# A folding stage whose three bias products are made as rows in three column tiles, then spread or turned by products with ones

## The chip, the cores and the metric

One Trainium2 chip, one core in use. The metric is the device time of one execution in microseconds (us); smaller is better. The engines are TensorE (PE, with its weight loads listed apart as PEld), VectorE (DVE), ScalarE (ACT), GpSimd (POOL) and SyncE (SP).

## The reference

One decoder layer on x (2048 x 256): self-attention with 16 heads, a cross-attention over a context of 1601 rows, and a feed-forward product with three-valued weights. The part that this case is about stands in front of the cross-attention. Cut to it:

```python
Q = q @ Wq.T + bq            # q is the normalised x; Wq is 1024 x 256
K = k @ Wk.T + bk            # k = v = the context
V = v @ Wv.T + bv
e = jnp.einsum('bsd,btd->bst', Q, K) / jnp.sqrt(jnp.float32(d_k))
e = jnp.where(mask == 0, MASK_FILL, e)
a = jax.nn.softmax(e, axis=-1)
y = jnp.einsum('bst,btd->bsd', a, V)
return y @ Wo.T + bo
```

The kernel never forms Q, K or V of width 1024. It first folds the weights: `w_qk` = Wq^T Wk and `w_vo` = Wv^T Wo^T, both 256 x 256. Of the biases three folded products of length 256 are left, each a sum over 1024 = 8 chunks of 128:

- bk with Wq, and bk with bq as a 257th number. It shifts all scores of a query alike, and is needed only for the masked ones: VectorE multiplies each normalised row with it (`row_w`, the same on all 128 partitions).
- bv with Wo^T, which together with bo is added to every row of x (`row_b`, the same on all partitions).
- bq with Wk, which is added to each folded query (`bias_c`, one number for each partition, in two columns).

## The kernel before, in words

The kernel has three stages with a barrier of all engines between them: `self_attention`, `fold` and `cross`. Only `fold` changes. It takes the attention output `attn` in four blocks of 512 rows: TensorE turns a block (step `turn`), multiplies it with `wo` (`output`), VectorE adds the result to x and normalises it, TensorE turns the normalised block (`norm`) and multiplies it with `w_qk` (`query`). Between these steps lie the weight products, called jobs, and the first products of the context with `w_vo` (`value`). One written list, `ORDER`, sets the order on TensorE and on ScalarE; VectorE and GpSimd follow a loop of their own over the four blocks.

The jobs before: job 0 makes `row_w` by 8 products whose stationary operand is one column of bk repeated 128 times, so that the sum appears on all partitions at once; job 1 makes `row_b` in the same way from bv; jobs 2 and 3 make `w_qk`; jobs 4 and 5 make `w_vo`; job 6 makes `bias_c`, by 16 products with 128 x 128 weights and one moving column. All operands are float32, and each such product stands in the trace as two weight loads and two matmuls. Two banks of PSUM, `w_bank[0]` and `w_bank[1]`, take the jobs in turn. VectorE copies `row_w`, adds block 0 to x (`add(0)`), makes `row_b`, and then starts `norm(0)`; from there it runs `norm` and `add` in turn. ScalarE copies the results of jobs 2 to 6.

Step `norm(tb)` of TensorE waits for the normalised rows `xn` of VectorE, step `output(tb)` for `add(tb-1)` of VectorE, and step `value` for `add(3)`.

Of the kernel before, what the change touches and what calls it, by code (L numbers as in the profile page):

```python
# [20 lines left out]
ALU = mybir.AluOpType  # L21
ACT = mybir.ActivationFunctionType
# [3 lines left out]
P = 128  # L26
# [764 lines left out]
def fold(nc, ctx, io, keep, psum):  # L791
# [4 lines left out]
    def sb(name, shape, dt=F32):  # L796
        return ctx.enter_context(nc.sbuf_tensor(name, shape, dt))

    def sem(name):
        return ctx.enter_context(nc.semaphore(name))  # L800
# [11 lines left out]
    w_vo, ones = keep["w_vo"], keep["ones"]  # L812
    row_w = sb("row_w", [P, E + 1])
    row_b = sb("row_b", [P, E])
    ffn_w = sb("ffn_w", [P, EC, E])
    abs_sum = sb("abs_sum", [P, 1])
    limit = sb("limit", [P, 2])
# [37 lines left out]
    w_ready = sem("w_ready")  # L855
    w_copied = sem("w_copied")
    row_done = sem("row_done")
    tern_step = sem("tern_step")
    abs_ready = sem("abs_ready")
    abs_everywhere = sem("abs_everywhere")  # L860
# [7 lines left out]

    ORDER = [("turn", 0), ("job", 0), ("output", 0), ("job", 1), ("turn", 1), ("job", 2), ("output", 1),
             ("norm", 0), ("turn", 2), ("job", 3), ("output", 2), ("norm", 1), ("turn", 3), ("job", 4),  # L870
             ("output", 3), ("norm", 2), ("job", 5), ("job", 6), ("query", 0), ("sum", 0), ("value", 0),
             ("norm", 3), ("value", 1), ("query", 1), ("value", 2), ("query", 2), ("value", 3), ("query", 3)]
    in_n = [step for step in ORDER if step[0] in ("norm", "query")]

    with nc.Block() as block:  # L875
# [42 lines left out]
        def _(dve):  # L918
# [40 lines left out]
            for c in range(EC):  # L959
                dve.wait_ge(ctx_high, c + 1)  # L960
                nc.vector.tensor_tensor(ctx_parts[1][:, c, 0:S2], ctx_t[:, c, :], ctx_parts[0][:, c, 0:S2].bitcast(F32),
                                        ALU.subtract).then_inc(ctx_low, 1)
            dve.wait_ge(w_ready, 1)
            nc.vector.tensor_copy(row_w[:, :], w_bank[0][:, 0:E + 1]).then_inc(row_done, 1)
            add(0)

            dve.wait_ge(w_ready, 2)
            dve.wait_ge(b_o_loaded, 16)
            nc.vector.tensor_tensor(row_b[:, :], w_bank[1][:, 0:E], b_o[:, :], ALU.add).then_inc(row_done, 1)
            dve.wait_ge(row_done, 1)  # L970
            norm(0)
            with dve.Fori(1, NB) as tb:
# [22 lines left out]
        def _(act):  # L995
            def take(n):

                act.wait_ge(w_ready, n + 1)
                bank = w_bank[n % 2]
                dst = {2: w_qk[:, 0, :], 3: w_qk[:, 1, :], 4: w_vo[:, 0, :], 5: w_vo[:, 1, :], 6: bias_c[:, :]}[n]  # L1000
                last = nc.scalar.activation(dst, bank[:, 0:EC if n == 6 else E], ACT.Copy)
                last.then_inc(w_copied, 1)

            def turn_attn(tb):

# [10 lines left out]
            def query(tb):  # L1016

                act.wait_ge(n_ready, in_n.index(("query", tb)) * EC + EC)
                act.wait_ge(w_copied, 5)
                for c in range(EC):  # L1020
                    nc.scalar.activation(x2_t[:, c, tb, :], n_bank[c], ACT.Identity,
                                         bias=bias_c[:, c:c + 1]).then_inc(n_copied, 1)
                if tb == 0:
                    act.wait_ge(n_copied, in_n.index(("query", 0)) * EC + EC)
                    for h in range(2):
                        nc.scalar.activation(qc_parts[0][:, h, :, :], x2_t[:, :, 0, h * P:(h + 1) * P],
                                             ACT.Copy).then_inc(qc_high, 1)
# [7 lines left out]
            for c in range(EC):  # L1035
                nc.scalar.activation(ctx_parts[0][:, c, 0:S2], ctx_t[:, c, :], ACT.Copy).then_inc(ctx_high, 1)
            steps = {"turn": turn_attn, "norm": turn_norm, "query": query, "value": value,
                     "job": lambda n: take(n) if n >= 2 else None,
                     "output": lambda tb: None, "sum": lambda n: None}
            for what, n in ORDER:  # L1040
                steps[what](n)
# [2 lines left out]
        def _(pe):  # L1044
            def product(out, left, right, chunks):
                for e in range(chunks):
                    last = nc.tensor.matmul(out, left(e), right(e), start=e == 0, stop=e == chunks - 1)  # L1047
                return last

            def job(n):  # L1050
                if n >= 4:

                    pe.wait_ge(w_copied, n - 3)
                elif n >= 2:
                    pe.wait_ge(row_done, n - 1)
                bank, c = w_bank[n % 2], n % 2
                if n == 0:

                    last = product(bank[:, 0:E + 1], lambda e: b_k[:, e:e + 1].to_broadcast([P, P]),
                                   lambda e: cw_q[:, e, :], HC)  # L1060
                elif n == 1:
                    last = product(bank[:, 0:E], lambda e: b_v[:, e:e + 1].to_broadcast([P, P]),
                                   lambda e: cw_o[e], HC)
                elif n < 4:
                    last = product(bank[:, 0:E], lambda e: cw_q[:, e, c * P:(c + 1) * P],
                                   lambda e: cw_k[:, e, :], HC)
                elif n < 6:
                    last = product(bank[:, 0:E], lambda e: cw_v[:, e, c * P:(c + 1) * P],
                                   lambda e: cw_o[e], HC)
                else:  # L1070

                    for c in range(EC):
                        last = product(bank[:, c:c + 1], lambda e: cw_k[:, e, c * P:(c + 1) * P],
                                       lambda e: cw_q[:, e, E:E + 1], HC)
                last.then_inc(w_ready, 1)

            def turn(tb):
# [646 lines left out]
```

## Time and profile before

| what | us |
|---|---|
| median of 3 runs | 806.59 (806.47 to 808.57) |
| span of the profiled execution, first to last instruction | 803.3 |
| stage `self_attention` in it | 0 to 532.7 |
| stage `fold` | 532.7 to 605.7 |
| stage `cross` | 605.7 to 803.3 |

Of the profiled execution only the span is listed; the median of the runs shown is 3.3 us longer, which is the difference between the two ways of taking the time together with what lies around the span. TensorE's granted clock is written as a share of 2.4 GHz: 1.00 is 2.4 GHz and 0.50 is 1.2 GHz. A start time is counted from the span's first instruction. The modelled end of a matmul lies later than the start of the next one, so what a stretch of matmuls costs is read from its start to the start of what follows it.

### The profile page before, as it was taken

The numbers are of one execution on the slowest core, as the hardware profiler recorded it, in microseconds if no ns is written. First come the engines' busy times: TensorE is split into PE (matmuls) and PEld (weight loads), VectorE is DVE, ScalarE is ACT, GpSimd is POOL, SyncE is SP. The second block draws the span as 40 slices with busy tenths as digits, with TensorE's granted clock in tenths as the row PEclk, the third lists the DMA queues.
The fourth block names the chain that finished last, engine by engine and source line by source line (L and its number), as shares of the span: only waits on it lengthen the run. The fifth ranks groups of instructions, "written<-read, shape, count | busy, mean of one in ns | idle before, by whom it ended". The sixth has DMA issues, their size and how long they took to land. (4 is left out here: it accounts for less than half of the span.)

```text
span 803.3 us, 12189 instructions
## 1 busy us (share of the span) xinstructions
PE 745.3 (93%) x4329; PEld 397.5 (49%) x4329; DVE 619.4 (77%) x1107; ACT 427.0 (53%) x879; POOL 150.2 (19%) x171
## 2 busy tenths in 40 slices
PE   8874797999999999999999997989999999999997
PEld 5431232333223333223333332258767999999986
DVE  4899687888998889999888863036754788888886
ACT  1552363676567776656777775951233333333353
POOL 2564000000000000000000000002314455555520
PEclk9986698899999999999999998999999999999999
DMA  7797331020000000000090000030001222222103
GB/s 207 197 284 214 65 106 40 2 67 27 27 2 1 1 2 1 1 1 1 5 301 1 1 1 2 1 112 4 1 1 42 83 82 82 82 82 82 41 1 105
DMA packets 27152, 47.32 MB, mean 59 GB/s; under 512 B 6112, under 2 KB 23008, under 8 KB 26336
## 3 DMA queue, kind: packets, MB, share of 16 engines
q1 hardware_dynamic: 25184, 43.94, 18.3%
q10 hardware_dynamic: 1920, 2.75, 1.2%
q8 instruction: 29, 0.48, 0.3%
q14 instruction: 19, 0.16, 0.1%
HBM read 38.16 MB, written 8.39 MB: 58 GB/s over the span
## 5 line engine op out<-in xcount | busy, mean ns | idle before, releaser
L496 DVE TENSOR_REDUCE part_max<-psum 128x1 f32<-128x512 f32 (+3 forms) x560 | 341.5, 669 | 54.8 <-PE psum L682 49.7
L601 ACT ACTIVATE probs<-psum 128x512 f32<-128x512 f32 (+3 forms) x640 | 293.7, 540 | 155.2 <-PE psum L707 154.2
L682 PE MATMUL psum<-k_stack,q_stack 96*128 96x512 bf16 (+4 forms) x640 | 214.8, 364 | 18.6 <-DVE psum L482 11.3
L707 PE MATMUL psum<-q_stack,k_stack 98*128 98x512 bf16 (+4 forms) x640 | 202.3, 357 | 13.2 <-DMA q_stack<-shift 11.5
L719 PE MATMUL psum<-probs,v_all 128*17 128x512 f32 (+3 forms) x1280 | 149.3, 539 | 0.3
L682 PEld LDWEIGHTS psum<-k_stack,q_stack 96*128 96x128 bf16 (+1 forms) x640 | 60.1, 99 | 171.6 <-DVE part_max L496 121.1
L707 PEld LDWEIGHTS psum<-q_stack,k_stack 98*128 98x128 bf16 (+1 forms) x640 | 60.9, 99 | 94.4 <-ACT probs L601 39.2
L890 POOL MEMSET eps<- 128x4 f32 x1 | 0.1, 102 | 459.2 <-POOLq L283 459.2
L1503 PE MATMUL psum<-ctx_part,qc_part 128*128 128x402 f32 x384 | 77.2, 350 | 1.8 <-PEq L875 1.8
L1579 PE MATMUL psum<-v_parts,p_part 128*128 128x512 f32 (+3 forms) x416 | 77.3, 342 | 0.0
L1503 PEld LDWEIGHTS psum<-ctx_part,qc_part 128*128 128x128 f32 x384 | 69.6, 189 | 3.3 <-issue 2.6
L1579 PEld LDWEIGHTS psum<-v_parts,p_part 128*128 128x128 f32 (+1 forms) x416 | 63.8, 188 | 9.5
L1455 ACT ACTIVATE e<-e,neg 128x1601 f32<-128x1601 f32 x16 | 26.2, 1638 | 67.0 <-DVE neg L1330 62.5
L1297 POOL TENSOR_TENSOR e<-zeros_s,row_fill 128x1608 f32<-128x1608 f32 x16 | 45.8, 2866 | 30.9 <-PE psum L1549 30.9
L1381 DVE TENSOR_TENSOR p_part<-psum,p_part 128x512 fp32r<-128x512 f32 x64 | 34.7, 585 | 20.9 <-ACT p_part L1465 20.6
L1465 ACT ACTIVATE p_part<-psum 128x512 fp32r<-128x512 f32 x64 | 29.6, 517 | 32.6 <-PE psum L1549 32.6
L719 PEld LDWEIGHTS psum<-probs,v_all 128*17 128x17 f32 x1280 | 21.3, 95 | 49.5 <-ACT probs L601 36.9
L1326 DVE COPY_PREDICATED e<-mask,psum 128x1608 f32<-128x1608 int32 x16 | 32.0, 2000 | 9.4 <-PE psum L1503 8.7
L519 DVE RECIPROCAL rsum<-psum 128x16 f32<-128x16 f32 x16 | 4.1, 254 | 38.0 <-PE psum L693 37.5
L1328 DVE TENSOR_REDUCE neg<-e 128x1 f32<-128x1601 f32 x16 | 29.1, 1821 | 0.6
L1549 PE MATMUL psum<-ident,e 128*128 128x128 f32 (+1 forms) x208 | 28.2, 274 | 1.0 <-DVE p_part L1381 0.7
L1047 PE MATMUL psum<-q_stack 128*128 128x256 f32 (+2 forms) x128 | 26.5, 358 | 0.0
(146 smaller groups left out, 681.0 us busy)
## 6 DMA issues: line engine op xcount, KB each, us to landing
mask<-in_mask SPq DMA_DIRECT2D x16, 800.5 KB, 4.4
pieces<-k_stack SPq DMA_DIRECT2D x24, 256.0 KB, 4.7
q_stack<-pieces SPq DMA_DIRECT2D x24, 256.0 KB, 4.2
k_stack<-pieces SPq DMA_DIRECT2D x24, 256.0 KB, 4.5
x_sb<-in_x SPq DMA_DIRECT2D x4, 512.0 KB, 8.9
out<-x_sb SPq DMA_DIRECT2D x8, 256.0 KB, 2.2
q_stack<-in_ctxT SPq DMA_DIRECT2D x1, 1601.0 KB, 11.0
probs<-in_cos ACTq DMA_DIRECT2D x4, 256.0 KB
```

The lines of the kernel that those rows point to most:

```text
L496: nc.vector.tensor_reduce(part_max[:, h:h + m, r, c:c + 1], src, axis=AX_X, op=ALU.max).then_inc(m_read, 1)
L601: nc.scalar.activation(probs[:, s % 2, h, col:BLK], s_bank[h][:, col:BLK], ACT.Exp, scale=ATTN_SCALE).then_inc(exp_done, 1)
L682: last = nc.tensor.matmul(out, q_stack[b][0:rows, g * G + h, r * P:(r + 1) * P], k_stack[c][0:rows, g * G + h, 0:keys], start=True, stop=True)
L707: nc.tensor.matmul(s_bank[h][:, col:BLK], k_stack[s // TPB][0:rows, g * G + h, (s % TPB) * P:(s % TPB + 1) * P], q_stack[b][0:rows, g * G ...
L719: last = nc.tensor.matmul(o_bank[32 * h:32 * h + VW, col:BLK], v_all[:, s, g * G + h, :], probs[:, s % 2, h, col:BLK], start=s == 0, stop= ...
L1297: nc.gpsimd.tensor_tensor(e[:, h, :], zeros[:, :], value.to_broadcast([P, S2_EVEN]), ALU.add).then_inc(filled, 1)
L1326: nc.vector.copy_predicated(*quarters, e_bank[:, :, 0:QUARTER]).then_inc(e_taken, 1)
L1328: nc.vector.tensor_reduce(neg[:, h:h + 1], e[:, h, 0:S2], axis=AX_X, op=ALU.max).then_inc(max_done, 1)
L1381: nc.vector.tensor_tensor(p_parts[1][0:rows, j:j + m, :].rearrange("p j q -> p (j q)"), t_bank[n % 3][0:rows, 0:m * P], p_parts[0][0:rows, ...
L1465: nc.scalar.activation(p_parts[0][0:rows, j:j + m, :].rearrange("p j q -> p (j q)"), t_bank[n % 3][0:rows, 0:m * P], ACT.Copy).then_inc(p_ ...
L1503: last = nc.tensor.matmul(e_bank[:, n, 0:QUARTER], qc_parts[left][:, h, k, :], ctx_parts[right][:, k, c0:c1], start=(k, left, right) == pr ...
L1579: mm = nc.tensor.matmul(cols, p_parts[part][0:keys, j, :], values, start=j == 0 and part == 0, stop=end and part == 0)
```

## The change

Job 6 goes, and jobs 0 and 1 are written anew. Job 0 now makes all three products, each as a single row: one column of the bias is the stationary operand, and the three rows go to partitions 0, 32 and 64 of `w_bank[0]`, that is, to three column tiles of TensorE's array, in turn for each of the 8 chunks (24 products). ScalarE's `take(0)` copies the three rows into a small tile `rows`. Job 1 spreads two of them over all partitions by a product with a row of ones (one contraction row), and turns the third into two columns by products with a single one (two products of one moving column). VectorE now copies `row_w` and `bias_c` and makes `row_b` in one go after job 1, and `add(0)` comes ahead of them.

```diff
-             ("output", 3), ("norm", 2), ("job", 5), ("job", 6), ("query", 0), ("sum", 0), ("value", 0),
+             ("output", 3), ("norm", 2), ("job", 5), ("query", 0), ("sum", 0), ("value", 0),
...
-            dve.wait_ge(w_ready, 1)
-            nc.vector.tensor_copy(row_w[:, :], w_bank[0][:, 0:E + 1]).then_inc(row_done, 1)
             add(0)
 
             dve.wait_ge(w_ready, 2)
+            nc.vector.tensor_copy(row_w[:, :], w_bank[1][:, 0:E + 1]).then_inc(row_done, 1)
+            nc.vector.tensor_copy(bias_c[:, :], w_bank[1][:, 2 * E - EC:2 * E]).then_inc(bias_copied, 1)
             dve.wait_ge(b_o_loaded, 16)
-            nc.vector.tensor_tensor(row_b[:, :], w_bank[1][:, 0:E], b_o[:, :], ALU.add).then_inc(row_done, 1)
+            nc.vector.tensor_tensor(row_b[:, :], w_bank[0][:, 0:E], b_o[:, :], ALU.add).then_inc(row_done, 1)
...
+                if n == 0:
+                    for row, width in enumerate((E + 1, E, E)):
+                        nc.scalar.activation(rows[:, row, 0:width], w_bank[0][32 * row:32 * row + 1, 0:width],
+                                             ACT.Copy).then_inc(rows_copied, 1)
...
-                act.wait_ge(w_copied, 5)
+                act.wait_ge(bias_copied, 1)
...
-                    pe.wait_ge(row_done, n - 1)
+                    pe.wait_ge(row_done, 2)
+                    pe.wait_ge(bias_copied, 1)
...
-                    last = product(bank[:, 0:E + 1], lambda e: b_k[:, e:e + 1].to_broadcast([P, P]),
-                                   lambda e: cw_q[:, e, :], HC)
+                    for e in range(HC):
+                        for row, left, right in ((0, b_k, cw_q[:, e, :]), (32, b_v, cw_o[e]), (64, None, cw_k[:, e, :])):
+                            one = cw_q[:, e, E:E + 1] if left is None else left[:, e:e + 1]
+                            width = E + 1 if row == 0 else E
+                            last = nc.tensor.matmul(bank[row:row + 1, 0:width], one, right,
+                                                    start=e == 0, stop=e == HC - 1)
                 elif n == 1:
-                    last = product(bank[:, 0:E], lambda e: b_v[:, e:e + 1].to_broadcast([P, P]),
-                                   lambda e: cw_o[e], HC)
+
+                    pe.wait_ge(ones_set, 1)
+                    pe.wait_ge(rows_copied, 3)
+                    nc.tensor.matmul(w_bank[1][:, 0:E + 1], ones[0:1, :], rows[:, 0, :], start=True, stop=True)
+                    nc.tensor.matmul(w_bank[0][:, 0:E], ones[0:1, :], rows[:, 1, 0:E], start=True, stop=True)
+                    for c in range(EC):
+                        last = nc.tensor.matmul(w_bank[1][:, 2 * E - EC + c:2 * E - EC + c + 1],
+                                                rows[:, 2, c * P:(c + 1) * P], ones[0:1, 0:1],
+                                                start=True, stop=True)
...
-                else:
-
-                    for c in range(EC):
-                        last = product(bank[:, c:c + 1], lambda e: cw_k[:, e, c * P:(c + 1) * P],
-                                       lambda e: cw_q[:, e, E:E + 1], HC)
```

TensorE before, from the first `output` to job 2; `q_stack` is the memory in which all weights of the stage lie, so L1047 is a job:

```order
L1091 MATMUL psum<-q_stack,attn_t 128x256 [waits x_added,a_copied]
L1091 MATMUL psum<-q_stack,attn_t 128x256 x7
L1047 MATMUL psum<-q_stack 128x256 x8
L1082 MATMUL psum<-ident,attn 128x128 [waits a_copied]
L1082 MATMUL psum<-ident,attn 128x128 x7
L1047 MATMUL psum<-q_stack 128x256 [waits row_done]
```

The same place of the changed kernel, with the end of job 0 (L1070) ahead of it:

```order
L1070 MATMUL psum<-q_stack 1x257
L1070 MATMUL psum<-q_stack 1x256 x2
L1104 MATMUL psum<-q_stack,attn_t 128x256 [waits x_added,a_copied]
L1104 MATMUL psum<-q_stack,attn_t 128x256 x7
L1076 MATMUL psum<-rows,ones 128x257 [waits rows_copied,ones_set]
L1077 MATMUL psum<-rows,ones 128x256
L1079 MATMUL psum<-ones,rows 128x1 x2
L1095 MATMUL psum<-ident,attn 128x128 [waits a_copied]
L1095 MATMUL psum<-ident,attn 128x128 x7
L1053 MATMUL psum<-q_stack 128x256 [waits bias_copied,row_done]
```

Job 1 is four short products in place of eight long ones, and waits for ScalarE's copies of the rows; job 2, one `turn` later, waits for `row_b` and `bias_c` where it waited for `row_w`.

VectorE before, from the start of the stage to the first statistics (L931):

```order
L961 TENSOR_TENSOR ctx_part<-q_stack,ctx_part 128x1601 [waits ctx_high] x2
L964 COPY row_w<-psum 128x257 [waits w_ready]
L924 TENSOR_TENSOR x_sb<-psum,x_sb 128x512 [waits y_ready] x2
L969 TENSOR_TENSOR row_b<-psum,b_o 128x256 [waits b_o_loaded,w_ready]
L931 BN_STATS stats<-x_sb 128x6 [waits row_done,x_added]
```

VectorE in the changed kernel, the same place:

```order
L964 TENSOR_TENSOR ctx_part<-q_stack,ctx_part 128x1601 [waits ctx_high] x2
L927 TENSOR_TENSOR x_sb<-psum,x_sb 128x512 [waits y_ready] x2
L969 COPY row_w<-psum 128x257 [waits w_ready]
L970 COPY bias_c<-psum 128x2
L972 TENSOR_TENSOR row_b<-psum,b_o 128x256 [waits b_o_loaded]
L934 BN_STATS stats<-x_sb 128x6 [waits row_done,x_added]
```

The copy of `row_w` has moved behind `add(0)`, and a copy of `bias_c` has come to it.

## Rows read from the trace of the kernel before

**Rows 1.** The page's first part: busy time and share of the span, by engine.

```profile
span 803.3 us, 12189 instructions
PE 745.3 (93%) x4329; PEld 397.5 (49%) x4329; DVE 619.4 (77%) x1107; ACT 427.0 (53%) x879; POOL 150.2 (19%) x171
```

**Rows 2.** Busy time by stretch: start:end, length, engines, then PE clock, DMA share, GB/s.

```profile
532.70:605.70 73.00, 70.03 (x322) 54.66 (x322) 43.72 (x108) 21.01 (x37) 16.10 (x20) 0.95 0.10 32
533.20:536.70 3.50, 3.50 (x13) 2.96 (x12) 0.00 (x0) 3.43 (x4) 0.00 (x0) 0.52 0.56 133
577.20:580.70 3.50, 3.50 (x33) 3.47 (x33) 2.81 (x8) 0.38 (x1) 0.00 (x0) 1.00 0.00 0
581.00:584.60 3.60, 3.60 (x5) 1.33 (x4) 2.05 (x8) 0.07 (x1) 1.72 (x3) 0.53 0.00 0
527.50:529.50 2.00, 1.85 (x28) 0.97 (x24) 0.26 (x1) 1.06 (x5) 0.00 (x0) 1.00 0.00 0
```

**Rows 3.** TensorE in order of time, start of the stage: start, length, instruction, count.

```profile
532.72 1.54 PE L1082 MATMUL psum<-ident,attn 128*128 128x128 f32 x8 [1.53 <-PEq L283]
534.05 4.89 PE L1047 MATMUL psum<-q_stack 128*128 128x257 f32 x16
538.78 3.62 PE L1091 MATMUL psum<-q_stack,attn_t 128*128 128x256 f32 x16
542.23 3.62 PE L1047 MATMUL psum<-q_stack 128*128 128x256 f32 x16
545.69 1.03 PE L1082 MATMUL psum<-ident,attn 128*128 128x128 f32 x8
```

**Rows 4.** VectorE in order of time, from `row_w` to the last normalisation.

```profile
541.57 0.42 DVE L964 COPY row_w<-psum 128x257 f32<-128x257 f32 x1
541.90 1.28 DVE L924 TENSOR_TENSOR x_sb<-psum,x_sb 128x512 f32<-128x512 f32 x2
545.89 0.42 DVE L969 TENSOR_TENSOR row_b<-psum,b_o 128x256 f32<-128x256 f32 x1 [2.71 <-PE psum L1047]
546.23 1.40 DVE L931 BATCH_NORM_STATS2 stats<-x_sb 128x6 f32<-128x256 f32 x4
...
555.53 1.29 DVE L924 TENSOR_TENSOR x_sb<-psum,x_sb 128x512 f32 x2 [0.16 <-issue]
...
566.60 1.29 DVE L924 TENSOR_TENSOR x_sb<-psum,x_sb 128x512 f32 x2 [0.39 <-issue]
...
577.64 1.29 DVE L924 TENSOR_TENSOR x_sb<-psum,x_sb 128x512 f32 x2 [0.35 <-issue]
...
582.46 1.38 DVE L941 TENSOR_SCALAR xn<-x_sb,mv,rstd 128x256 f32 x4 [1.41 <-POOL rstd L902]
...
588.60 0.14 DVE L977 TENSOR_SCALAR beta<-psum 128x1 f32<-128x1 f32 x1
```

**Rows 5.** TensorE in order of time, from the third `output` on.

```profile
568.04 3.69 PE L1091 MATMUL psum<-q_stack,attn_t 128*128 128x256 f32 x16 [0.54 <-DVE x_sb L924]
572.84 1.09 PE L1102 MATMUL psum<-ident,xn 128*128 128x128 f32 x8 [1.11 <-DVE xn L941]
573.77 7.09 PE L1047 MATMUL psum<-q_stack 128*128 128x256 f32 x48
580.72 5.38 PE L1112 MATMUL psum<-x_t,w_qk 128*128 128x512 f32 x8
585.93 0.28 PE L1121 MATMUL psum<-abs_sum,ones 128*128 128x1 f32 x2
586.07 1.97 PE L1129 MATMUL psum<-w_vo,q_stack 128*128 128x256 f32 x8
587.88 1.04 PE L1102 MATMUL psum<-ident,xn 128*128 128x128 f32 x8
588.76 1.89 PE L1129 MATMUL psum<-w_vo,q_stack 128*128 128x256 f32 x8
590.49 3.60 PE L1112 MATMUL psum<-x_t,w_qk 128*128 128x512 f32 x8
593.92 1.89 PE L1129 MATMUL psum<-w_vo,q_stack 128*128 128x256 f32 x8
```

**Rows 6.** Self-attention's last products with `v_all`: four column tiles, float32.

```profile
527.99 0.13 PEld L719 LDWEIGHTS psum<-probs,v_all 128*17 128x17 f32 x8
527.99 0.63 PE L719 MATMUL psum<-probs,v_all 128*17 128x256 f32 x8
...
528.55 0.33 PE L693 MATMUL psum<-ident,out_t 128*128 128x128 f32 x1
```

**Rows 7.** ScalarE in order of time: the first copies out of PSUM.

```profile
535.57 1.06 ACT L1009 ACTIVATE attn_t<-psum 128x512 f32<-128x512 f32 x2
546.39 1.08 ACT L1009 ACTIVATE attn_t<-psum 128x512 f32<-128x512 f32 x2 [9.76 <-PE psum L1082]
550.22 0.38 ACT L1001 ACTIVATE w_qk<-psum 128x256 f32<-128x256 f32 x1 [2.75 <-PE psum L1047]
```

**Rows 8.** The one product with a single contraction row: instruction, count, shortest/median/longest ns.

```profile
L1607 PEld LDWEIGHTS psum<-top,ones x2: 181/182/184, 788.3 to 788.4; 1*128 1x128 f32 x2
L1607 PE MATMUL psum<-top,ones x2: 245/256/266, 788.3 to 788.4; 1*128 1x1 f32 x2
```

More of the change, by code:

```diff
@@ L814, in fold @@
     row_b = sb("row_b", [P, E])
+    rows = sb("rows", [1, 3, E + 1])
     ffn_w = sb("ffn_w", [P, EC, E])
@@ L857, in fold @@
     row_done = sem("row_done")
+    rows_copied = sem("rows_copied")
+    bias_copied = sem("bias_copied")
     tern_step = sem("tern_step")
@@ L998, in take @@
                 act.wait_ge(w_ready, n + 1)
[L999 to L1002, printed above, removed]
+                if n == 0:
+                    for row, width in enumerate((E + 1, E, E)):
+                        nc.scalar.activation(rows[:, row, 0:width], w_bank[0][32 * row:32 * row + 1, 0:width],
+                                             ACT.Copy).then_inc(rows_copied, 1)
+                elif n >= 2:
+                    dst = {2: w_qk[:, 0, :], 3: w_qk[:, 1, :], 4: w_vo[:, 0, :], 5: w_vo[:, 1, :]}[n]
+                    nc.scalar.activation(dst, w_bank[n % 2][:, 0:E], ACT.Copy).then_inc(w_copied, 1)
             def turn_attn(tb):
@@ L1037, in _ @@
             steps = {"turn": turn_attn, "norm": turn_norm, "query": query, "value": value,
-                     "job": lambda n: take(n) if n >= 2 else None,
+                     "job": take,
                      "output": lambda tb: None, "sum": lambda n: None}
@@ L1066, in job @@
                                    lambda e: cw_k[:, e, :], HC)
-                elif n < 6:
+                else:
                     last = product(bank[:, 0:E], lambda e: cw_v[:, e, c * P:(c + 1) * P],
                                    lambda e: cw_o[e], HC)
-                else:
-                    for c in range(EC):
-                        last = product(bank[:, c:c + 1], lambda e: cw_k[:, e, c * P:(c + 1) * P],
-                                       lambda e: cw_q[:, e, E:E + 1], HC)
                 last.then_inc(w_ready, 1)
```

## The prediction, made before the result was known

> **What bounds the kernel now.** I read the page's busy times first: TensorE is busy for 93% of the span [rows 1], so it is the first suspect everywhere, but an average over three stages does not say what bounds the stage that changes. The table of stretches does: in `fold`, 532.7 to 605.7, TensorE is busy for 70.0 of 73.0 us [rows 2]. The order in time then shows where the missing 3 us lie and who stands behind them. On TensorE the steps follow one another without a gap [rows 3], except ahead of the third `output` and the third `norm`, where it idles 0.54 and 1.11 us and waits for VectorE [rows 5]. VectorE is a second chain. Its `row_b` at 545.89 waits for job 1 of TensorE (2.71 us idle), and from the statistics at 546.23 on it waits for nobody on TensorE: the `add` of blocks 1, 2 and 3 start at 555.53, 566.60 and 577.64, 11.07 and 11.04 us apart, with only "issue" ahead of them [rows 4]. That is longer than TensorE's round there. So two chains run side by side, TensorE's own, and VectorE's, which is started by job 1. They meet at `norm(3)`: VectorE has the rows ready at 582.46 + 1.38 = 583.84 [rows 4], but TensorE comes to it only at 587.88 [rows 5]. Today TensorE is the later one, by 4.0 us (587.88 - 583.84, less 0.04 for the signal, the distance from job 1's end at 542.23 + 3.62 = 545.85 to `row_b` [rows 3, 4]). Behind it TensorE has no gap down to the barrier, and `cross` starts on the barrier, so what `norm(3)` gains, the kernel gains.
>
> The clock matters too. It is at its lower level, 1.2 GHz, in two places: from 533.2 to 536.7 (0.52 granted), after the thin end of the self-attention, and from 581.0 to 584.6 (0.53), directly after the stretch 577.2 to 580.7 in which job 6 did its 33 one-column matmuls [rows 2].
>
> **The change part by part, on TensorE.**
>
> *Job 6 removed.* Job 5 and job 6 stand in one row, 573.77 to the next start at 580.72, 6.95 us [rows 5]. Job 5 is the size of the old job 1, 542.23 to 545.69 = 3.46 us [rows 3], so job 6 is 3.49 us.
>
> *The clock after it.* The first `query` takes 580.72 to 585.93 = 5.21 us; the next one of the same size takes 590.49 to 593.92 = 3.43 us [rows 5]. The difference of 1.78 us is the price of the lower clock. With dense products from job 5 straight into `query(0)` I expect no fall there, so this goes as well.
>
> *Old job 1 removed, new job 1 in.* Minus 3.46 us. The new one: two products of 257 and 256 columns are four matmuls at 3.46/16 = 0.216 us each, 0.87 us; two products of one column with 128-column weights are four matmuls at job 6's pace, 3.49/32 = 0.109 us, 0.44 us. They use one contraction row, another tiling of the array; the nearest row on entering and leaving a tiling is the four-tile group of the self-attention, 527.99 to 528.55 = 0.56 us for two rounds of 256 columns where 0.43 would be streaming, so 0.13 us [rows 6]. For the form itself the trace has one example, weight load 0.18 and matmul 0.26 us, an isolated one [rows 8], and it is not dearer than the full form. Sum 1.44, taken as 1.5 us; bounds 1.3 (no switch cost) and 2.1 (each of four products pays 0.13 and its own 0.2 us of weight load is half exposed).
>
> *Its wait for the three copies.* ScalarE copies a 128x256 result in 0.38 us [rows 7]; three take about 1.1 us. It is free then, between 536.6 and 546.39 [rows 7], and the cover is `output(0)`, 3.45 us long [rows 3]. So nothing; without that cover, 1.1 us. What is queued behind these copies on ScalarE is the pair for `turn(1)`, which runs only at 546.39 today.
>
> *Job 0.* The old one is 16 matmuls from 534.05 to 538.78 = 4.73 us, 6 of them at the lower clock (0.43 us each), 10 at the higher [rows 3]. The new one is 48, as 16 rounds of three column tiles. Do three tiles run together? The products with `v_all` say yes: 8 float32 matmuls of 256 columns in four tiles take 0.56 us, where one after another they would need 8 x 0.216 = 1.73 [rows 6]. That is two rounds at 0.28, or 0.216 a round plus the 0.13 for the switch. A round of three tiles should be no dearer. If a round costs the bare 0.216, job 0 takes 4.73 + 0.13 = 4.86; if each of the 10 fast rounds costs 0.28, 5.4. In its favour: nothing in job 0 waits, so TensorE's queue can fill during the slow rounds. 96 instructions (with weight loads) need about 4.0 us at the densest pace near here, 52 in 2.0 us from 527.5 to 529.5 [rows 2], less than the 4.7 us they have. I take +0.2 us; bounds 0 and +0.7.
>
> A rule bears on this. The row shows all eight weight loads of the group over in 0.13 us, while its matmuls run for 0.63 us [rows 6]: loads for other column tiles of the same rows do proceed under running matmuls. The Trainium skill, "TensorE: Matmul & The Clock Gate", Part 3, says that loads overlap running matmuls only when the row group differs, and gives 2.38x for three column tiles. All tiles here share their row groups, so by it the loads would be exposed; the trace does not agree, and I price it below as a rival.
>
> *Job 2's new wait.* It needs `row_b` and `bias_c`, one `turn` (0.9 us; a step of the same eight transposes takes 572.84 to 573.77 = 0.93 [rows 5]) after job 1. VectorE needs about 0.2 us for the signal and the matmul's tail, then 0.33 for `row_w` (541.57 to 541.90), 0.1 for `bias_c` (the nearest row is 0.14 for one column out of PSUM) and 0.34 for `row_b`, together 0.97, and a signal back [rows 4]. So job 2 waits 0.2 us, bounds 0 and 0.5. Behind it on TensorE stands only `output(1)`, which had its inputs long before.
>
> TensorE's own chain to `norm(3)`: -3.49 - 1.78 - 3.46 + 1.5 + 0.2 + 0.2 = **-6.8 us**, before any wait for VectorE.
>
> **VectorE's chain.** `row_b` started at 545.89, 3.66 us after job 1's start at 542.23. Now job 1 takes 1.5 us plus the same 0.2 of tail: `row_w` starts at 543.93 + job 0's 0.2 = 544.1. `add(0)`, 541.90 to 543.18, is done by then. `row_w` and `bias_c` add 0.43 us, so `row_b` starts at 544.55, and the statistics at 544.9 instead of 546.23: **-1.3 us**. All of VectorE's rounds shift by this, since it waits for nothing else. Its loop has nothing added or removed.
>
> **The sum.** `norm(3)` starts when both are there. TensorE would be at 587.88 - 6.8 = 581.1; VectorE's rows are there at 583.9 - 1.3 = 582.6. VectorE decides, and TensorE waits the rest at the third `output`, the third `norm` and at `norm(3)`. The gain is 587.88 - 582.6 = 5.3 us. From there to the barrier nothing else is near: VectorE's own remainder of the stage starts at 588.60 [rows 4] and moves with its chain, and the `value` and `query` steps are TensorE's, without a gap between them [rows 5]. Span 803.3 - 5.3 = 798.0; the median of the runs stands 3.3 us above the span, so 806.6 - 5.3 = **801.3 us** (-0.66%).
>
> **The rivals.** A measurement of this kernel can tell about 0.3%, 2.4 us, from no change. Below, 5.5 us is the gain if job 0 keeps its old length.
>
> 1. *The tiles do not overlap* when each is one column wide and is accumulated over and over (the `v_all` group uses each tile for one product at a time, then does other work). Then job 0 is 48 matmuls in a row: 6 x 0.43 + 42 x 0.216 to 0.28 = 11.7 to 14.3 us against 4.73, +7.0 to +9.6. Both chains start from job 0, so all of it lands: 806.6 - 5.5 + 8.3 = **809.4**, slower. The range is 808.1 to 810.7; it eats the gain from job 0 at 10.2 us on, and is slower by over 0.3% from 12.6 us on. Against it: [rows 6], 3.1 times as fast as serial. Chance 0.08.
>
> 2. *The clock stays low through job 0.* The second of the two clock falls followed 3.5 us of matmuls that used little of the array [rows 2]; the new job 0 fills three columns of 128. Then its 16 rounds cost 0.43 each, 6.9 instead of 4.73, and part of `output(0)` runs slow too: half to all of its 3.45 us again. Total +2.2 + 1.3 to 3.5 = +3.5 to +5.7; 806.6 - 5.5 + 4.4 = **805.5**, within 0.3%. For it: the fall after job 6. Against it: job 6 moves one column for each 128-column load, while job 0 streams 256 columns without a pause. Chance 0.11.
>
> 3. *Loads are exposed.* The tiles overlap, but each of the 16 rounds pays a load, 0.09 to 0.1 us (the 0.13 us of the eight loads is nearly one load's length) [rows 6]: +1.5 us, 806.6 - 5.5 + 1.6 = **802.7**. This is the way of the rule cited above; by its 2.38x, a cited figure, three products of 3.46 us would take 4.4 us at the higher clock, 0.9 more. Chance 0.11.
>
> 4. *VectorE gains nothing*, because job 1 in its new form is dear or its three operations come late; then `norm(3)` is at 583.9 and the kernel at 806.6 - 4.0 = **802.6**. Chance 0.06.
>
> My forecast has 0.64, with a range of its own of 800.2 to 802.4 (job 0 between -0.2 and +0.7, job 1 between 1.3 and 2.1, run to run a few tenths).
>
> **How the numbers follow.** Faster by over 0.3% means below 804.2: the forecast, rivals 3 and 4, 0.81. Within 0.3%: rival 2 but for its upper end, 0.11. Slower: rival 1 for the most part (above 809.0) and the last of rival 2, 0.08. The range is 799.6 to 806.0: below, VectorE's chain shifting by as much as TensorE's 6.8 us would allow, above, rival 2's middle; it leaves out rival 1 and the end of rival 2.
>
> **What would show each step.** In the changed kernel's trace: job 0's 48 matmuls take 4.7 to 5.4 us from 534.05; more than 10 us is rival 1, a granted clock of 0.5 after 537 is rival 2, 6.3 us at a full clock is rival 3. Job 1's matmuls take about 1.5 us; TensorE idles about 0.2 us ahead of job 2; the first statistics of VectorE start near 544.9. The clock is 1.00 from 540 to the barrier. `query(0)` takes 3.4 us. `norm(3)` starts near 582.6 with a wait for VectorE ahead of it, and the barrier comes at about 600.4. If `norm(3)` is early and the kernel isn't, the cover behind it was misjudged; if the clock falls in one of the new waits for VectorE, up to 1.8 us is given back.

## The result, and the profile after

| | median, us | range | runs |
|---|---|---|---|
| before | 806.47 | 805.21 to 808.57 | 5 |
| after | 800.96 | 799.34 to 801.69 | 5 |

The ratio is 0.993, with a 95% interval of 0.9913 to 0.9947. The forecast was 801.3 us and faster.

One remark on reading the times. Where `fold` begins in an execution varies: in the fourteen profiles of this study its first matmul on TensorE starts between 531.7 and 534.7 us, whatever the kernel. Within the stage the times repeat: in three profiles of the kernel before, the fourth `norm` stands 55.16, 55.17 and 55.16 us after that first matmul. So below, places in the stage are counted from its first matmul, 532.72 before [rows 3] and 534.71 after, and the medians of the timed runs only confirm them.

The page of the kernel after, first part:

```profile
span 799.9 us, 12178 instructions
PE 740.5 (93%) x4321; PEld 389.4 (49%) x4321; DVE 619.3 (77%) x1108; ACT 428.2 (54%) x881; POOL 150.5 (19%) x171
```

The share of TensorE is as before [rows 1]; it says nothing of what happened. The execution with this profile took 801.69 us, 1.8 more than its span. A second profile of the kernel before took 805.91 for a span of 804.1, also 1.8. If the same holds for the first profile, whose own time is not listed, then of the 3.3 us that stood between span and median ahead of the prediction 1.5 came from a profiled execution that was shorter than the median one. The prediction took the gain off the median and was not hurt by it.

TensorE in order of time after the change, the start of the stage (start, length, instruction, count), which answers to [rows 3]:

```profile
534.71 1.44 PE L1095 MATMUL psum<-ident,attn 128*128 128x128 f32 x8 [1.53 <-PEq L283]
536.07 4.90 PE L1070 MATMUL psum<-q_stack 128*1 128x257 f32 x48
540.90 3.72 PE L1104 MATMUL psum<-q_stack,attn_t 128*128 128x256 f32 x16
544.55 0.69 PE L1076 MATMUL psum<-rows,ones 1*128 1x257 f32 x2
545.09 0.59 PE L1077 MATMUL psum<-rows,ones 1*128 1x256 f32 x2
545.53 0.50 PE L1079 MATMUL psum<-ones,rows 1*128 1x1 f32 x4
545.95 1.09 PE L1095 MATMUL psum<-ident,attn 128*128 128x128 f32 x8
546.94 3.72 PE L1053 MATMUL psum<-q_stack 128*128 128x256 f32 x16
```

Job 0 (L1070) has three times the matmuls of before, 48 for 16, and takes 540.90 - 536.07 = 4.83 us against 4.73. Counted from the stage's first matmul, the step behind it starts at 6.19 us against 6.06; in the seven profiles with this form of job 0 it is 6.19 or 6.20, in the five with the old form 6.06. Job 1 (L1076 to L1079) takes 545.95 - 544.55 = 1.40 us against 3.46.

VectorE in order of time after the change, which answers to [rows 4]:

```profile
544.13 1.28 DVE L927 TENSOR_TENSOR x_sb<-psum,x_sb 128x512 f32<-128x512 f32 x2
546.06 0.43 DVE L969 COPY row_w<-psum 128x257 f32<-128x257 f32 x1 [0.65 <-PE psum L1079]
...
546.80 1.40 DVE L934 BATCH_NORM_STATS2 stats<-x_sb 128x6 f32<-128x256 f32 x4
...
582.99 1.38 DVE L944 TENSOR_SCALAR xn<-x_sb,mv,rstd 128x256 f32 x4 [1.41 <-POOL rstd L905]
```

The first statistics start 12.09 us into the stage, before 13.51: VectorE's chain is 1.42 us ahead, and at the last `xn` still is (48.28 against 49.74).

TensorE after the change, from the third `output` to the next stage (L1516), which answers to [rows 5]:

```profile
568.59 3.69 PE L1104 MATMUL psum<-q_stack,attn_t 128*128 128x256 f32 x16 [0.62 <-DVE x_sb L927]
573.39 1.09 PE L1115 MATMUL psum<-ident,xn 128*128 128x128 f32 x8 [1.11 <-DVE xn L944]
574.32 3.62 PE L1053 MATMUL psum<-q_stack 128*128 128x256 f32 x16
577.78 3.60 PE L1125 MATMUL psum<-x_t,w_qk 128*128 128x512 f32 x8
581.22 0.28 PE L1134 MATMUL psum<-abs_sum,ones 128*128 128x1 f32 x2
581.36 1.97 PE L1142 MATMUL psum<-w_vo,q_stack 128*128 128x256 f32 x8
584.43 1.09 PE L1115 MATMUL psum<-ident,xn 128*128 128x128 f32 x8 [1.10 <-DVE xn L944]
...
602.76 4.65 PE L1516 MATMUL psum<-ctx_part,qc_part 128*128 128x402 f32 x24 [1.76 <-PEq L878]
```

Job 5 goes straight into the first `query`, which takes 581.22 - 577.78 = 3.44 us where it took 5.21. The fourth `norm` now waits for VectorE, and stands 49.72 us into the stage in place of 55.16: 5.44 us earlier. `cross` begins at 68.05 in place of 73.44, and takes 197.1 us in both. Its first matmuls in the kernel before:

```profile
606.16 4.66 PE L1503 MATMUL psum<-ctx_part,qc_part 128*128 128x402 f32 x24 [1.76 <-PEq L875]
```

The medians differ by 5.5 us.

The busy time by stretch after the change (start:end, length, engines, clock, DMA) shows where the clock was low in this stage, which answers to [rows 2]:

```profile
536.00:538.50 2.50, 2.50 (x19) 0.79 (x21) 0.00 (x0) 2.50 (x4) 0.00 (x0) 0.50 0.53 154
538.00:539.00 1.00, 1.00 (x12) 0.36 (x9) 0.00 (x0) 0.62 (x2) 0.00 (x0) 0.66 0.28 60
539.00:540.50 1.50, 1.50 (x27) 0.66 (x21) 0.44 (x1) 0.00 (x0) 0.00 (x0) 1.00 0.92 266
550.00:580.00 30.00, 28.27 (x146) 23.74 (x145) 23.70 (x63) 6.76 (x14) 9.62 (x8) 1.00 0.00 1
```

It came back to 1.00 at about 538.7 (0.66 of that slice is a third at full speed), while job 0 ran with its one-column weights, and did not fall again in the stage.

### The profile page after: what moved, and what is told of

It is laid out like the page before. It is cut to its first block and busy times, and to the rows that moved or that the text cites. A ratio compares the mean times of both kernels' runs of the same rounds, so it can differ in the third digit from the quotient of the medians.

```text
span 799.9 us, 12178 instructions
## 1 busy us (share of the span) xinstructions
PE 740.5 (93%) x4321; PEld 389.4 (49%) x4321; DVE 619.3 (77%) x1108; ACT 428.2 (54%) x881; POOL 150.5 (19%) x171
## 3 DMA queue, kind: packets, MB, share of 16 engines
q1 hardware_dynamic: 25184, 43.94, 18.3%
## 5 line engine op out<-in xcount | busy, mean ns | idle before, releaser
L1516 PE MATMUL psum<-ctx_part,qc_part 128*128 128x402 f32 x384 | 77.2, 350 | 1.8 <-PEq L878 1.8
L1516 PEld LDWEIGHTS psum<-ctx_part,qc_part 128*128 128x128 f32 x384 | 69.6, 189 | 3.3 <-issue 2.6
L389 POOL TENSOR_TENSOR q_stack<-q_stack 128x512 f32<-128x512 f32 x16 | 22.2, 1410 | 14.2 <-DVE q_stack L439 14.2
```

Of the source, the lines that this page charges most:

```text
L1516: last = nc.tensor.matmul(e_bank[:, n, 0:QUARTER], qc_parts[left][:, h, k, :], ctx_parts[right][:, k, c0:c1], start=(k, left, right) == pr ...
```

## The experiments

### Do the three column tiles make the difference? (`one_tile`)

```diff
-                        for row, left, right in ((0, b_k, cw_q[:, e, :]), (32, b_v, cw_o[e]), (64, None, cw_k[:, e, :])):
+                        for row, left, right in ((0, b_k, cw_q[:, e, :]), (1, b_v, cw_o[e]), (2, None, cw_k[:, e, :])):
...
+                            out = (w_bank[0][0:1, 0:E + 1], w_bank[1][0:1, 0:E], n_bank[0][0:1, 0:E])[row]
```

> The changed kernel, with its three rows made in one column tile (partition 0 of three banks) instead of three. Theory (column tiles run side by side, one tile runs one matmul at a time): job 0's 48 matmuls go one after another, 6 at 0.43 us and 42 at 0.216, 11.7 us in place of 4.83; both chains start behind it, so the stage and the kernel are 6.9 us longer than the changed kernel: about 807.9 us, 1.4 more than before the change. Rival (the overlap comes from the weights being one column wide, or from the queue, not from the tiles): job 0 stays near 4.8 us and the kernel near 801.

TensorE in order of time, job 0 and what follows it:

```profile
533.26 11.59 PE L1070 MATMUL psum<-q_stack 128*1 128x257 f32 x48
544.78 3.72 PE L1103 MATMUL psum<-q_stack,attn_t 128*128 128x256 f32 x16
```

The same 48 matmuls in one tile take 11.52 us in place of 4.83. Counted from the stage's first matmul (531.68 in this profile), the step behind them starts at 13.10 in place of 6.19: 6.91 us for the 32 matmuls beyond 16, 0.216 each. The kernel took 806.95 us, ratio to before 1.0013 (1.0000 to 1.0027), 6.0 above the changed kernel's median; in the stage the fourth `norm` comes 6.90 us later than in the changed kernel (56.62 against 49.72). The overlap is that of the tiles, and it carries the whole change: without it nothing is gained.

### Must neighbours be in different tiles? (`rows_in_turn`)

```diff
-                    for e in range(HC):
-                        for row, left, right in ((0, b_k, cw_q[:, e, :]), (32, b_v, cw_o[e]), (64, None, cw_k[:, e, :])):
+                    for row in (0, 32, 64):
+                        for e in range(HC):
+                            left, right = {0: (b_k, cw_q[:, e, :]), 32: (b_v, cw_o[e]), 64: (None, cw_k[:, e, :])}[row]
```

> The changed kernel, with the three rows in their three column tiles, but made one after another: 8 products of the first row, then 8 of the second, then 8 of the third. Theory (TensorE takes products in order and only looks a little way ahead, so neighbours must be in different tiles): no overlap but at the two joints, job 0 takes 11.0 to 11.7 us, the kernel about 807.5. Rival (each tile has a queue deep enough to take the other rows' products past a waiting one): job 0 near 4.8 us, kernel near 801.

```profile
535.94 10.16 PE L1071 MATMUL psum<-q_stack 128*1 128x257 f32 x48
546.03 3.72 PE L1105 MATMUL psum<-q_stack,attn_t 128*128 128x256 f32 x16
```

Job 0 takes 10.09 us, a little under the forecast: at each of the two joints the next row's products begin while some three matmuls of the last one are still to come, and these overlap. The matmuls that run between 539.8 and 540.6, at the first joint (the first row's have 257 columns, the second's 256):

```profile
L1071 PE MATMUL psum<-q_stack x10: 377/378/382, 539.4 to 540.5; 128*1 128x257 f32 x6, 128*1 128x256 f32 x4
```

Otherwise three tiles in this order are worth as little as one. The kernel took 806.52 us, ratio 0.9997 (0.9984 to 1.0011). TensorE does let a product for a free tile past a waiting one, but only over a few matmuls, so the three rows must alternate.

### What is job 6 worth, and who sets the stage without it? (`job6_gone`)

The kernel before, without job 6's products, so that `bias_c` gets no right value:

```diff
...
-                    for c in range(EC):
-                        last = product(bank[:, c:c + 1], lambda e: cw_k[:, e, c * P:(c + 1) * P],
-                                       lambda e: cw_q[:, e, E:E + 1], HC)
+                    return
```

> The kernel before with job 6 left out and nothing else changed; the two columns of bias_c are then copied from what job 4 left in the bank, so the query bias is not the reference's. Theory (two chains meet at the fourth norm step): TensorE alone would gain 3.49 for job 6 and 1.78 for the clock, 5.3 us, but VectorE's rows are only there 4.0 us before TensorE comes today, so the gain is 4.0 us: about 802.5 us, and TensorE waits 1.3 us for VectorE ahead of that step. Rival (TensorE alone sets the stage): 5.3 us, 801.2. Rival (the clock falls anyway): 3.5 us, 803.0, and the first query step takes 5.2 us.

TensorE around the fourth `norm`:

```profile
576.49 3.59 PE L1109 MATMUL psum<-x_t,w_qk 128*128 128x512 f32 x8
579.92 0.28 PE L1118 MATMUL psum<-abs_sum,ones 128*128 128x1 f32 x2
580.06 1.97 PE L1126 MATMUL psum<-w_vo,q_stack 128*128 128x256 f32 x8
583.13 1.09 PE L1099 MATMUL psum<-ident,xn 128*128 128x128 f32 x8 [1.10 <-DVE xn L941]
```

The first `query` takes 3.43 us, and the fourth `norm` now waits for VectorE. With the stage's first matmul at 531.98 it stands at 51.15, 4.01 us earlier than before: VectorE's chain, not TensorE's 5.3 us, sets the gain. The runs gave 803.51 us, ratio 0.9959 (0.9941 to 0.9977), 3.0 us less than before and not 4.0. In the profile part of the rest went in `cross`: it took 198.6 us in place of 197.1, with a stretch at the lower clock near its end, which the profiles of before and after don't have there:

```profile
785.10:788.50 3.40, 3.40 (x18) 3.40 (x18) 1.85 (x3) 3.40 (x4) 0.00 (x0) 0.50 0.00 0
```

The profile of `rows_in_turn` has the same (198.7 us, clock 0.50 from 791.3 to 794.7). Its cause is open, and whether every execution of these two kernels has it is not shown; with 1.5 us at stake near the end, a whole run is a blunt tool for terms of this size.

### Is it the one-column stretch that brings the clock down? (`job6_mixed`)

The kernel before, with job 6's products laid between those of job 5, two behind each:

```diff
...
+                    for e in range(HC):
+                        mm = nc.tensor.matmul(bank[:, 0:E], cw_v[:, e, c * P:(c + 1) * P], cw_o[e],
+                                              start=e == 0, stop=e == HC - 1)
+                        if e == HC - 1:
+                            mm.then_inc(w_ready, 1)
+                        for k in range(EC):
+                            last = nc.tensor.matmul(w_bank[0][:, k:k + 1], cw_k[:, e, k * P:(k + 1) * P],
+                                                    cw_q[:, e, E:E + 1], start=e == k == 0,
+                                                    stop=e == HC - 1 and k == EC - 1)
...
```

> The kernel before with job 6's 16 one-column products laid between the 8 products of job 5, two behind each; the work is the same. Theory (a stretch of 3.5 us of one-column matmuls by itself lets the clock fall): the clock stays up, the first query step takes 3.43 in place of 5.21 us, jobs 5 and 6 together still take 6.95, the kernel gains 1.8 us: about 804.7. Rival (the clock goes by the work of a longer stretch, or mixing exposes weight loads): no gain, 806.5, or slower by up to 1 us.

```profile
582.66 3.68 PE L1120 MATMUL psum<-x_t,w_qk 128*128 128x512 f32 x8
586.18 0.28 PE L1129 MATMUL psum<-abs_sum,ones 128*128 128x1 f32 x2
```

The `query` takes 3.52 us, jobs 5 and 6 together 6.94 as before, and the fourth `norm` stands at 53.48, 1.68 us earlier. The runs gave 804.97 us, ratio 0.9968 (0.9951 to 0.9984): 1.6 us less with the very same work in another order. The mixture kept the clock. The next experiment shows why this alone does not prove that the length of the stretch was the reason.

### Job 6 put back into the changed kernel (`job6_back`, twice), and doubled (`job6_twice`)

Its 16 products write a bank that nobody reads; the doubled form has `2 * EC` in place of `EC` for the columns.

```diff
-             ("output", 3), ("norm", 2), ("job", 5), ("query", 0), ("sum", 0), ("value", 0),
+             ("output", 3), ("norm", 2), ("job", 5), ("job", 6), ("query", 0), ("sum", 0), ("value", 0),
...
```

> The changed kernel with the old job 6 put back behind job 5; its result goes to a bank that nobody reads. Theory: 3.49 us and the clock's 1.78 come back, less TensorE's wait of 1.10 us for VectorE ahead of the fourth norm step, which absorbs its part: 4.2 us more than the changed kernel, about 805.1, that is 1.4 us less than before the change, which is just what VectorE's chain gained at its start. The first query step takes 5.2 us again. Rival (the fall of the clock needed what stood around it before): 2.4 us more, 803.4.

```profile
573.63 7.09 PE L1053 MATMUL psum<-q_stack 128*128 128x256 f32 x48
580.58 3.68 PE L1129 MATMUL psum<-x_t,w_qk 128*128 128x512 f32 x8
584.10 0.28 PE L1138 MATMUL psum<-abs_sum,ones 128*128 128x1 f32 x2
```

And the busy time of the 3.5 us behind job 6, with a clock of 1.00 where [rows 2] has 0.53:

```profile
580.60:584.10 3.50, 3.50 (x11) 1.59 (x11) 2.08 (x10) 0.00 (x0) 1.39 (x3) 1.00 0.00 0
```

The forecast missed and the rival was right. Job 6 is back in full (573.63 to 580.58 = 6.95 us with job 5), but the clock did not fall, and the `query` takes 3.52 us. The kernel took 803.29 us, ratio 0.9956 (0.9941 to 0.9972); the fourth `norm` stands at 52.03, 2.31 us later than in the changed kernel: 3.49 of job 6 and 0.08 at the `query`, less TensorE's wait of 1.26 us ahead of the fourth `norm` (3.07 us from start to start in place of 1.81), which it uses up. I then took the clock for chance from one execution to the next; the next profiles test that, with one kernel whose stretch is twice as long.

> The kernel before, profiled once more. In its first profile the clock fell after job 6; with job 6 put back into the changed kernel it did not, though job 6 was the same there. Theory (whether 3.5 us of one-column matmuls bring the clock down depends on when they fall in the execution, so it changes from one execution to the next): the first query step takes either 5.2 us or 3.5 us, and the two profiles asked for here need not agree. Rival (something in the kernel before makes it certain): 5.2 us in both.

> The kernel before, a third profile: as for the second. Theory: 3.5 or 5.2 us. Rival: 5.2 us.

> The changed kernel with job 6 put back, a second profile. Theory (from one execution to the next): the first query step may take 3.5 or 5.2 us. Rival (the kernel decides): 3.5 us again.

> The changed kernel with job 6 put back and doubled: 32 one-column products, 7.0 us. Its result goes to columns that nobody reads. Theory (a stretch of such matmuls brings the clock down, and twice the length does so in every execution): the clock falls, some of the added matmuls or the first query step run at 1.2 GHz, and the way from job 5's start to the end of the first query step is 3.46 + 7.0 + 3.43 us plus 1.7 or more, 15.6 us at least. Rival (the first profile's fall had another cause): 13.9 us.

The kernel before, third profile (the second reads the same, 581.55 to 586.76):

```profile
580.05 5.38 PE L1112 MATMUL psum<-x_t,w_qk 128*128 128x512 f32 x8
585.27 0.28 PE L1121 MATMUL psum<-abs_sum,ones 128*128 128x1 f32 x2
```

The changed kernel with job 6 put back, second profile:

```profile
579.79 3.68 PE L1129 MATMUL psum<-x_t,w_qk 128*128 128x512 f32 x8
583.30 0.28 PE L1138 MATMUL psum<-abs_sum,ones 128*128 128x1 f32 x2
```

The changed kernel with job 6 doubled, and its busy time by stretch:

```profile
572.15 12.41 PE L1053 MATMUL psum<-q_stack 128*128 128x256 f32 x80
584.42 5.25 PE L1129 MATMUL psum<-x_t,w_qk 128*128 128x512 f32 x8
589.51 0.28 PE L1138 MATMUL psum<-abs_sum,ones 128*128 128x1 f32 x2
...
580.80:584.40 3.60, 3.60 (x19) 3.60 (x19) 3.43 (x7) 0.00 (x0) 1.94 (x1) 0.50 0.00 0
```

Three profiles of before give 5.21 or 5.22 us, two of `job6_back` 3.52 and 3.51. That speaks against chance, and for the kernel as what decides. What differs in the stretch itself is when it runs; jobs 0 and 1 differ too, but they lie over 30 us earlier, with the clock at 1.00 in between. In the kernel before it lies 44.5 to 48.0 us into the stage (577.2 to 580.7), and the clock falls at 48.2; in `job6_back` the same 3.49 us lie 43.1 to 46.6 us into it, 1.4 us earlier, and the clock stays. Doubled (the stage's first matmul stands at 532.53 in that profile), they begin at 43.1 again and go on to 51.9 us, and the clock falls, at 48.2 us again. So the changed kernel's other parts do not keep the clock up, and I take it that where a stretch of one-column matmuls lies in time decides along with its length. I have no experiment that moves the stretch alone, by small steps, so that is argued and not shown, and how far it can be moved stays open; and `job6_mixed` shows that the mixture kept the clock in its place, not that it would in any. The doubled kernel needed 17.36 us from job 5's start to the end of the `query`, 3.5 more than its work at the higher clock (3.46 + 7.0 + 3.43), since part of its own added matmuls ran slow too (809.52 us in its one run).

### What bounds the stage now? (`late_bias`, `rows_later`, `both`)

VectorE's chain is late at all three of TensorE's waits. Two edits shorten it. `late_bias` takes GpSimd's additions out of its loop:

```diff
-                pool.wait_ge(row_done, 2)
-                pool.wait_ge(xn_ready, tb * TPB + TPB)
+            def add_bias(tb):
...
+            pool.wait_ge(row_done, 2)
+            pool.wait_ge(xn_ready, NB * TPB)
+            for tb in range(NB):
+                add_bias(tb)
```

> The changed kernel, with GpSimd's four additions of row_b to x moved behind its loop. Theory (VectorE bounds the changed stage, and its second dot product of each block takes 2.35 us instead of 0.48 only because GpSimd adds at the same time): VectorE's three rounds ahead of the last norm step lose 1.87 us each, the waits of TensorE for VectorE (0.62, 1.11 and 1.10 us) go, TensorE is the bound again, and the kernel gains 2.8 us: about 798.2. The additions take 9.5 us at the end of the stage and are over before the barrier. Rival (the long dot product has another cause): no gain, 801.0. Rival (the additions slow VectorE's last steps past the barrier): 801 or more.

GpSimd's first addition and VectorE's second dot product of the first block in the changed kernel:

```profile
551.80 2.35 POOL L911 TENSOR_TENSOR x_sb<-x_sb,row_b 128x1024 f32 x1 [1.68 <-DVE xn L944]
552.09 2.34 DVE L950 CUSTOM_DVE_ANT_0 dump<-xn,row_w 128x256 f32<-128x256 f32 x1
```

In `late_bias`, the same dot product, GpSimd's four additions, and TensorE's fourth `norm`:

```profile
550.95 0.48 DVE L953 CUSTOM_DVE_ANT_0 dump<-xn,row_w 128x256 f32<-128x256 f32 x1
...
581.26 10.54 POOL L910 TENSOR_TENSOR x_sb<-x_sb,row_b 128x1024 f32<-128x1024 f32 x4
...
579.85 1.04 PE L1118 MATMUL psum<-ident,xn 128*128 128x128 f32 x8
```

The dot product is 0.48 us and no longer 2.34; TensorE has no listed wait for VectorE left in the stage. The fourth `norm` stands at 46.27, 3.45 us earlier than in the changed kernel, where I expected 2.8. The median is 796.53 us, ratio to before 0.9872 (0.9849 to 0.9895). The price is moved and not gone: beside the additions, which take 10.54 us where I expected 9.5, three late operations of VectorE take 2.57, 2.72 and 2.84 us (581.51 to 589.5) that take 0.48, 0.69 and 0.68 in the changed kernel. But nobody is held up by them there: the additions are over at 591.80, and the way from the fourth `norm` to the next stage's first matmul stays 18.3 us. The difference in the gain is worth a look: the three gaps of 0.62, 1.11 and 1.10 us are counted from the modelled end of a matmul. From start to start the same steps take 4.24, 4.80 and 3.07 us with the waits and 3.46, 3.45 and 1.81 without, and that makes 3.4.

`rows_later` moves VectorE's three copies behind the first block's statistics, and gives the spread bv row a bank of its own. `take_rows` is the three copies; `norm` runs it between `bn_aggr` and the wait for `rstd`, and job 2 no longer waits for the copies:

```diff
-            norm(0)
+            norm(0, take_rows)
...
-                    nc.tensor.matmul(w_bank[0][:, 0:E], ones[0:1, :], rows[:, 1, 0:E], start=True, stop=True)
+                    nc.tensor.matmul(n_bank[0][:, 0:E], ones[0:1, :], rows[:, 1, 0:E], start=True, stop=True)
```

> The changed kernel, with VectorE's three copies moved from ahead of the first block's statistics to behind them, where VectorE waits 1.4 us for GpSimd anyway; the spread bv row goes to a bank of its own, so that job 2 need not wait. Theory (VectorE's chain bounds the stage from its start): the statistics start when the first add is done, 1.4 us earlier, and so does all of VectorE's chain; TensorE's waits shrink by as much: 1.4 us less than the changed kernel, about 799.5. Rival (TensorE or the barrier bounds): no gain, 801.0.

```profile
543.40 1.40 DVE L934 BATCH_NORM_STATS2 stats<-x_sb 128x6 f32<-128x256 f32 x4 [0.15 <-DVE x_sb L927]
...
546.83 1.38 DVE L945 TENSOR_SCALAR xn<-x_sb,mv,rstd 128x256 f32<-128x256 f32 x4 [0.77 <-DVE row_b L974]
```

The statistics start 1.29 us earlier in the stage than in the changed kernel (10.80 for 12.09), the wait ahead of `xn` shrinks from 1.41 to 0.77 since the copies fill it, and the fourth `norm` comes at 48.49, 1.23 earlier. The median is 798.60 us, ratio 0.9906 (0.9884 to 0.9928).

> Late additions and later copies together. Theory (TensorE is the bound as soon as VectorE's chain is 2.8 us shorter, whichever way): no more than the late additions alone, plus the 0.1 us that job 2 waited: 2.9 us less than the changed kernel, about 798.0. Rival (the two gains add up): 4.2 us less, 796.8.

```profile
579.86 1.04 PE L1123 MATMUL psum<-ident,xn 128*128 128x128 f32 x8
```

Both together put the fourth `norm` at 46.11, 0.16 us ahead of `late_bias` alone: the gains do not add up, TensorE is the bound again, and the rest is job 2's wait. The median is 796.37 us, ratio 0.9868 (0.9849 to 0.9888), which beats both kernels of this case. By the stage alone `both` is 3.66 us shorter than the changed kernel; the medians, from different comparisons with the kernel before, differ by 4.6, more than that but within their intervals.

## Why the prediction was right, by its own steps

- **Job 0 in three tiles.** Forecast +0.2 us (bounds 0 and +0.7), measured +0.10 by the job's own start and +0.13 from the stage's first matmul, which repeats from profile to profile. A round of three tiles costs what one full-width matmul did, both at the lower clock and at the higher. Rival 1 fell with `one_tile`: it would have been right for one tile, or for rows in turn.
- **Weight loads hidden (rival 3).** The view of L1070 alone (count, shortest/median/longest, first and last start) shows it:

```profile
L1070 PEld LDWEIGHTS psum<-q_stack x48: 79/84/128, 536.1 to 540.4; 128*1 128x1 f32 x48
```

  48 loads of 0.08 us would be 4 us by themselves, in a job of 4.83 us that is full of streaming; they lie under the other matmuls. In `one_tile`, with the same 48 loads and 0.216 us a matmul, they are hidden as well, so this is not a gift of the tiles. The Trainium skill, "TensorE: Matmul & The Clock Gate", Part 3, ties the overlap of loads with running matmuls to different row groups. Here all loads share their row groups and overlap all the same, so the measurement decides. The 2.38x that the same part of the Trainium skill gives for three column tiles is near the 11.52/4.83 = 2.39 of these runs. That is chance: the two times hold 2.6 us (three tiles) and 2.2 us (one tile) at the lower clock, and the first of them the switch as well. The 32 matmuls that `one_tile` has beyond 16 cost 0.216 us each, and the changed kernel's 16 rounds cost what 16 matmuls did but for 0.13 us: round for round the factor is 3.
- **Job 1.** Forecast 1.5 us, measured 1.40. What I had left out is that a switch of tiling is paid again on the far side: `output(0)` takes 3.65 us in place of 3.45, and the `turn` behind job 1 0.99 in place of 0.87, of which 0.06 is job 2's wait (0.93 in `rows_later`). The sum to job 2's start was still right: forecast 12.3 us into the stage, measured 12.23.
- **Its wait for ScalarE.** Forecast nothing; the three copies took 1.18 us in all under `output(0)`, and no gap stands ahead of job 1.
- **Job 2's wait.** Forecast 0.2 us; no gap is listed, but `rows_later`, which takes the wait away, starts and runs job 2 0.16 us faster.
- **The clock.** Forecast -1.78 us, and so it was: the `query` went from 5.21 to 3.44. The step's size held and its reason was too simple: the prediction lays the fall to job 6's matmuls alone, and in `job6_back` the same matmuls, 1.4 us earlier in the stage, bring no fall. Rival 2 had the row against it right: streaming with one-column weights let the clock rise 4.0 us into the stage (538.7), as before (536.7 [rows 2]). Its sum has two slips that touch nothing else: half of 3.45 us is 1.7 and not 1.3, and its upper end, 806.8, lies within the 0.3% and not beyond it.
- **VectorE's chain.** Forecast -1.3 us, measured -1.42 at the statistics and -1.46 at the last `xn`. `job6_gone` confirms the 4.0 us between the chains.
- **The sum.** Forecast 5.3 us, measured 5.44 at the fourth `norm`, 5.39 at the barrier, 5.5 between the medians. The prediction's claim that VectorE decides holds: TensorE waits for VectorE in three places. Its -6.8 us for TensorE's own chain can be read off `late_bias`, where no listed wait for VectorE holds it up: the fourth `norm` at 46.27, against 53.10 before (55.16 less the two waits there, 0.71 and 1.35 from start to start), is 6.83 earlier.

## What to carry to other kernels

Where two engines run chains of their own and meet, work out the gain of each chain and take the smaller; here the removal of job 6 alone gave 4.0 of the 5.3 us that it saved on TensorE (`job6_gone`), and the last 1.4 us of the gain came with VectorE's earlier start. The next gain lay on VectorE too. Sums of one row each are cheap in column tiles when consecutive products go to different tiles, and nearly as dear as serial ones when they don't. Read a wait's worth from start to start and not from the idle time listed.

## What the hardware showed that I had not expected

A stretch of 3.49 us of one-column matmuls brought the clock from 2.4 to 1.2 GHz in three of three profiles when it ended 48.0 us into the stage, and, in another kernel, in none of two when it ended at 46.6; the cost where it fell was 1.78 us. Products for a free column tile pass waiting ones over about three matmuls (10.09 for 11.52 us in `rows_in_turn`). And VectorE's dot product of 0.48 us takes 2.34 while GpSimd adds 128x1024 floats beside it; with those four additions moved to the end of the stage, TensorE's fourth `norm` came 3.45 us earlier.
